# One routed-attention program on eight cores: first norm by tile, maxima in another order, keys loaded from ScalarE's queue

## The chip, the cores and the metric

The program runs on all 8 NeuronCores of one Trainium2 chip; each core does a quarter of a megakernel's two layers for its own 256 rows (half of one of four sequences), with no exchange between cores. The metric is the device time of the slowest core in microseconds (us). Engines are named TensorE (PE), VectorE (DVE), ScalarE (ACT), GpSimd (POOL) and SyncE (SP); PEld is TensorE's weight load.

## The reference

For x of 4 x 512 x 128 and a context of 4 x 32 x 128 (D = 128, 16 heads of 8):

```python
x = x + xattn(layernorm(x), ctx)          # softmax attention over 32 keys, 16 heads
x = x + moe(layernorm(x))                 # 8 experts 128x128, softmax gate, best 2, bias be
x = x + memory(ctx, layernorm(x))         # last 256+256 rows kept, 32 rows compressed by a convolution
x = x + swiglu_moe(layernorm(x))          # 8 experts of 176 hidden units, best 2
```

The attention is `softmax((norm(x) Wq + bq)(ctx Wk + bk)^T / sqrt(8)) (ctx Wv + bv) Wo + bo`, the norm `(x - mean) / sqrt(var + 1e-5)` over the 128 features of a row. The bias part of the first experts is `sum over e of gate[n, e] * be[e, :]`.

## The kernel before, in words

A core's 256 rows are two tiles of 128 rows, TAIL and HEAD; TAIL comes first everywhere (`ORDER`). The whole program is straight-line code, one instruction stream per engine, written out by hand; an engine runs its stream in order, and semaphores (`wait_ge`, `then_inc`) tie the streams together. DMAs are issued in the order in which they stand in a stream: SP's issues x, the keys pack (context transposed, Wk, Wq and their biases in one array), the attention pack and then the large weights; ScalarE's issues one small row of biases.

The first stage, up to about 13 us, is the attention. TensorE first runs 15 matmuls on zeros (`keep_clock`, L683) whose results nobody reads, then the key projection (L689), one more such matmul, and for each tile the transpose of the normalised x (L695) with a filler matmul behind it, then the query projections (L699). ScalarE copies what TensorE makes out of its accumulator banks: the keys (KT_hi, L348), the transposed x (L351) and the queries (q_hi, L354). VectorE makes the first norm (`moments` L429, `variance` L433, `offset` L441, then GpSimd's power L288, then `normalise` L449), the keys spread over heads (K_all_hi, L541) and the low parts of keys and queries; matrix products in full precision are three passes, high x high, low x high and high x low (`three_passes`, L673 to L677).

To keep the exponentials small, the maximum over a head's keys is subtracted: TensorE multiplies each tile's queries with all keys (L704), VectorE reduces that to negated maxima per head (negmax, L554), TensorE transposes them (`maxima_transposed`, L720), ScalarE copies that (negmaxT, L358), and TensorE adds them to the scores (`less_maxima`, L715). The scores are in four chunks of 4 heads x 32 keys, each `scores(c)` and then `less_maxima(c)`; ScalarE takes the exponentials (probsT, L361) and 16 value matmuls (L749) follow. `less_maxima` of any chunk needs both tiles' maxima. The value projection (L726, L729) fills V_aug, which the value matmuls read.

`BY_TILE` names the norms whose GpSimd power is issued tile by tile with a semaphore step for each; in the others one power serves both tiles. Later, the first experts' gates are transposed (L806), copied by ScalarE (gate0T, L386) and multiplied with the expert biases be_pad (L819) while VectorE adds up the mixed experts (L606).

Of the kernel before, what the change touches and what calls it, by code (L numbers as in the profile page):

```python
# [14 lines left out]
def block_program(nc, x_rows, key_pack, bias_rows, attn_pack, ffn0_pack, be, conv_pack, ctx_rows, w13_pack, w2_pack, out):  # L15
# [10 lines left out]
    P = 128  # L26
# [26 lines left out]

    LNS = 4
    NORM = (1, 3)
    BY_TILE = (2, 3)

    PIECES0 = (slice(0, XW // 2), slice(XW // 2, W0))
    PIECES = (slice(0, P * ((NCH + 1) // 2)), slice(P * ((NCH + 1) // 2), EH))
# [10 lines left out]
    with es:  # L70
        def sb(name, shape, dt=f32):
            return es.enter_context(nc.sbuf_tensor(name, shape, dt))
# [4 lines left out]
        def flat(v):  # L77
            names = " ".join("abcd"[:len(v.shape) - 1])
            return v.rearrange(f"p {names} -> p ({names})")
# [28 lines left out]
        attn_in = sb("attn_in", [P, 2 * D])  # L108
        Wv, Wo = [attn_in[:, D * i:D * i + D] for i in range(2)]
        ffn0_in = sb("ffn0_in", [P, W0])  # L110
        be_pad = sb("be_pad", [P, D])
        conv_w = sb("conv_w", [P, CONV, D])
        ctx_pad = sb("ctx_pad", [P, D])
        w13_in = sb("w13_in", [P, 2, EH])
# [47 lines left out]

        scaled, weight = sb("scaled", [P, TILES, E]), sb("weight", [P, TILES, E])
        gate_hilo = sb("gate_hilo", [P, TILES, 2 * E], f32r)
        gate0T = sb("gate0T", [P, S])
        gate1T = sb("gate1T", [P, S], f32r)
        weighted = sb("weighted", [P, TILES, E // 2, D])
        mixed = sb("mixed", [P, TILES, D])
# [77 lines left out]
        def cols(t):  # L246
            return slice(P * t, P * t + P)
# [7 lines left out]
        @block.sync  # L255
        def _(sp):
            sp.dma_start(flat(x[:, :, :]), x_rows).then_inc(ld_x, 16)
            sp.dma_start(keys_in[:, :], key_pack).then_inc(ld_keys, 16)
            sp.dma_start(attn_in[:, :], attn_pack).then_inc(ld_attn, 16)
            sp.dma_start(ffn0_in[:, :], ffn0_pack).then_inc(ld_ffn0, 16)  # L260
            sp.dma_start(w13_in[:, 0, :], w13_pack[:, 0:EH]).then_inc(ld_w1, 16)
            sp.dma_start(w13_in[:, 1, :], w13_pack[:, EH:2 * EH]).then_inc(ld_w3, 16)
            sp.dma_start(flat(conv_w[:, :, :]), conv_pack).then_inc(ld_conv, 16)
            sp.dma_start(w2_in[:, :], w2_pack).then_inc(ld_w2, 16)

            sp.wait_ge(pads_zeroed, 2)
            sp.dma_start(be_pad[0:E, :], be).then_inc(ld_be, 16)
            sp.dma_start(ctx_pad[0:CTX, :], ctx_rows).then_inc(ld_ctx, 16)

            sp.wait_ge(yT_ready, 1)  # L270
            sp.dma_start(out, yT[:, :]).then_inc(stored, 16)
            sp.wait_ge(stored, 16)

        @block.gpsimd
        def _(pool):
            own = [0]

            def link(ins):

                own[0] += 1  # L280
                ins.then_inc(pool_step, 1)
                pool.wait_ge(pool_step, own[0])

            def deviation(k):

                for n, at in enumerate([slice(t, t + 1) for t in ORDER] if k in BY_TILE else [slice(0, TILES)]):
                    pool.wait_ge(var_ready[k], n + 1)
                    pool.tensor_tensor(rstd[:, k, at], var_eps[:, k, at], minus_half[:, at], ALU.pow).then_inc(rstd_ready[k], 1)  # L288

            pool.memset(minus_half[:, :], -0.5)  # L290
            link(pool.memset(diagonals[:, :], 0.0))
            pool.affine_select(out=diagonals[:, :], in_=diagonals[:, :], compare_op=ALU.not_equal, fill=1.0, base=P - CTX,
                               pattern=[[-1, 2 * P]], channel_multiplier=1).then_inc(ident_ready, 1)
            pool.memset(ones[:, :], 1.0).then_inc(ones_ready, 1)
            pool.memset(be_pad[:, :], 0.0).then_inc(pads_zeroed, 1)
            pool.memset(ctx_pad[:, :], 0.0).then_inc(pads_zeroed, 1)
            pool.memset(convZ[:, :, :], 0.0).then_inc(convZ_zeroed, 1)
            link(pool.memset(place_conv[:, :], 0.0))
            pool.memset(place_conv[0:1, P - COMP:P], 1.0).then_inc(places_ready, 1)
            deviation(0)  # L300

            pool.wait_ge(masks_ready, 2)
            pool.wait_ge(KT_lo, 1)
            pool.tensor_tensor(K_all[lo][:, :, :],
                               KT_p[lo][:, :].bitcast(f32).unsqueeze(1).broadcast_to([P, H, NKEY]),
                               head_mask[:, :].unsqueeze(2).broadcast_to([P, H, NKEY]), ALU.mult
                               ).then_inc(K_all_lo_ready, 1)
            pool.wait_ge(ffn0_hi_late, 1)
            pool.tensor_tensor(ffn0_p[lo][:, PIECES0[1]], ffn0_in[:, PIECES0[1]], ffn0_p[hi][:, PIECES0[1]].bitcast(f32),  # L309
                               ALU.subtract).then_inc(ffn0_lo, 1)  # L310
            deviation(1)
            pool.wait_ge(w1_negated, len(PIECES))
            pool.dma_start(w1_p[lo][:, :], w13_pack[:, 0:EH], accum_op=ALU.add).then_inc(w1_lo, 16)
            pool.wait_ge(w3_negated, len(PIECES))
            pool.dma_start(w3_p[lo][:, :], w13_pack[:, EH:2 * EH], accum_op=ALU.add).then_inc(w3_lo, 16)
            deviation(2)
            deviation(3)

        @block.scalar
        def _(act):  # L320
# [11 lines left out]
            def exponentials(k):  # L332
                act.wait_ge(below_ready[k], 1)
                act.activation(flat(ex[k][:, :, :]), flat(below[k][:, :, :]), ACT.Exp).then_inc(ex_ready[k], 1)

            act.wait_ge(seed_ready, 1)

            act.activation(scratch[:, 0:1], scratch[:, 1:2], ACT.Exp)
# [38 lines left out]
            for t in ORDER:  # L377
                act.wait_ge(expert_psum, 2 * turn(t))
                for e in range(DVE_E, E):
                    act.activation(weighted[:, t, e - DVE_E, :], ps_experts[t][1][:, D * (e - E // 2):D * (e - E // 2) + D],  # L380
                                   ACT.Copy, scale=weight[:, t, e:e + 1]).then_inc(weighted_ready, 1)
                if turn(t) == 1:

                    act.wait_ge(gateT_zeroed, 1)
                    act.wait_ge(gateT_psum[0], 1)
                    act.activation(gate0T[0:E, :], ps_gate0T[0:E, 0:S], ACT.Copy).then_inc(gateT_ready[0], 1)  # L386
            for at in PIECES:
                high_part(w1_p, w13_in[:, 0, :], at, w1_hi)
            act.wait_ge(convZ_psum, 1)
# [24 lines left out]
        def _(dve):  # L414
# [8 lines left out]
            def after(n):  # L423
                dve.wait_ge(dve_step, n)
# [3 lines left out]
            def moments(k, v, t):  # L428
                return step(dve.bn_stats(bn[:, k, t, :], v))  # L429

            def variance(k, t, made):
                after(made)
                return step(dve.bn_aggr(mean_var[:, k, t, :], bn[:, k, t, :]))  # L433
# [6 lines left out]
            def offset(k, tiles):  # L440
                dve.tensor_scalar(var_eps[:, k, tiles], mean_var[:, k, tiles, 1], EPS, None, ALU.add).then_inc(var_ready[k], 1)  # L441
# [88 lines left out]
            dve.tensor_copy(V_aug[:, :, :, DK:VW].rearrange("p c h a -> p c (h a)"),  # L530
                            key_head_mask[:, :].unsqueeze(1).broadcast_to([P, NC4, H4]))
            dve.wait_ge(ld_x, 16)
            made = {t: moments(0, x[:, t, :], t) for t in ORDER}
            done = {t: variance(0, t, made[t]) for t in ORDER}
            after(done[ORDER[-1]])
            offset(0, slice(0, TILES))
            normalise(0, x[:, TAIL, :], TAIL)
            normalise(0, x[:, HEAD, :], HEAD)
            dve.wait_ge(masks_ready, 2)
# [129 lines left out]
        def _(pe):  # L669
# [9 lines left out]
            def keep_clock(free_bank, n):  # L679


                for _ in range(n):
                    pe.matmul(free_bank[:, 0:S], idle_operand[:, 0:P], idle_operand[:, :], start=True, stop=True)  # L683
# [3 lines left out]
            keep_clock(bank[1], 15)  # L687
            pe.wait_ge(ld_keys, 16)
            pe.matmul(ps_keys[:, 0:NKEY], Wk, ctxT, start=True, stop=True).then_inc(k_psum, 1)  # L689
            keep_clock(bank[1], 1)  # L690

            pe.wait_ge(ident_ready, 1)
            for t in ORDER:
# [8 lines left out]
            for t in ORDER:  # L702
                pe.wait_ge(q_hi, turn(t))
                pe.matmul(ps_max[t][:, :], q_p[hi][:, cols(t)], flat(K_all[hi][:, :, :]), start=True, stop=True  # L704
                          ).then_inc(max_psum, 1)

            pe.wait_ge(K_all_lo_ready, 1)
            pe.wait_ge(q_lo, TILES)
# [12 lines left out]

            scores(0)
            maxima_transposed(TAIL)
            pe.wait_ge(ones_ready, 1)
            pe.wait_ge(ld_rows, 16)
            pe.matmul(ps_values[:, 0:D], ones[:, :], bv, start=True, stop=False)  # L726
            pe.wait_ge(ld_attn, 16)
            pe.wait_ge(heads_ready, 1)
            pe.matmul(ps_values[:, 0:D], flat(ctxT_heads[:, :, :]), Wv, start=False, stop=True).then_inc(v_psum, 1)  # L729

            maxima_transposed(HEAD)
            scores(1)
            pe.wait_ge(head_rows_ready, 1)
            pe.wait_ge(maxT_ready, TILES)
            less_maxima(0)
            less_maxima(1)
            scores(2)
            less_maxima(2)
            pe.wait_ge(V_ready, 1)
            scores(3)  # L740
# [61 lines left out]
            experts(HEAD, 0)  # L802
            experts(HEAD, 1)
            pe.wait_ge(gate_ready[0], 1)
            for t in range(TILES):
                last = pe.transpose(ps_gate0T[0:E, cols(t)], gate[0][:, t, :], ident)  # L806
            last.then_inc(gateT_psum[0], 1)


            pe.wait_ge(ld_be, 16)  # L810
            def add_weighted(t):
                for e in range(DVE_E, E):
                    pe.wait_ge(weighted_ready, (E - DVE_E) * (turn(t) - 1) + e - DVE_E + 1)
# [2 lines left out]
                return last  # L816

            def add_gated_bias(t):
                return pe.matmul(ps_mix[t][:, 0:D], gate0T[:, cols(t)], be_pad[:, :], start=(t == HEAD), stop=(t == TAIL))  # L819

            add_weighted(TAIL)
            pe.wait_ge(gateT_ready[0], 1)
# [157 lines left out]
```

## Time and profile before

| what | us |
|---|---|
| timed runs, slowest core | 46.84 and 47.73, median 47.28 |
| the profiled execution's own time | 46.57 |
| its span on core 3, the slowest | 44.8 |
| spans of the eight cores | 44.2 to 44.8 |
| TensorE busy | 40.4 (90%) |
| VectorE, ScalarE, GpSimd busy | 30.6, 22.7, 9.9 |

The span is the time from the first to the last instruction of a core; the execution's own time has the start and the end around it. A busy share is an average over stages with different limits: TensorE's 90% holds filler matmuls too. Times inside the trace count from the start of the span.

### The profile page before, as it was taken

What the parts mean: (1) busy time and instruction counts of PE and PEld (TensorE: products, weight loads), DVE (VectorE), ACT (ScalarE), POOL (GpSimd) and SP (SyncE); (2) the same over time, 40 slices, a digit from 0 to 9 for tenths busy, and PEclk for the clock granted to TensorE, in tenths of its full rate; (3) what the DMA queues carried; (4) which work ended last, traced back from release to release, by engine and by line L of the source; (5) the groups of instructions that cost most, each with busy time, mean ns of one, the idle gap of its engine ahead of it and who ended that gap; (6) DMA issues with size and microseconds to landing.
All of it is one profiled execution on the core that took longest, in us unless ns stands there. A gap on an engine that the chain in (4) does not pass through costs nothing.

```text
span 44.8 us, 815 instructions; the slowest of 8 cores (44.2 to 44.8 us)
## 1 busy us (share of the span) xinstructions
PE 40.4 (90%) x262; PEld 36.1 (81%) x262; DVE 30.6 (68%) x132; ACT 22.7 (51%) x57; POOL 9.9 (22%) x23
## 2 busy tenths in 40 slices
PE   0999998999999999999999998999999999999600
PEld 0999994679998779888997984999999999998200
DVE  2882664979244788999887797894559997667000
ACT  3942246047963729639993924279853333330300
POOL 4856017000092029540033344000000000000000
PEclk9999999999999999999999999999999999999999
DMA  0397899998996000669999980000000000000011
GB/s 0 91 237 66 241 294 316 282 337 243 326 312 239 35 15 0 50 70 186 224 201 196 206 161 0 0 0 0 0 7 0 15 0 0 0 0 0 0 56 61
DMA packets 1638, 5.00 MB, mean 112 GB/s; under 512 B 201, under 2 KB 738, under 8 KB 1634
## 3 DMA queue, kind: packets, MB, share of 16 engines
q1 hardware_dynamic: 1344, 3.51, 27.9%
q0 software_dynamic: 288, 1.44, 18.0%
q8 instruction: 2, 0.03, 0.3%
q14 instruction: 2, 0.02, 0.1%
q10 hardware_dynamic: 2, 0.00, 0.0%
HBM read 4.82 MB, written 0.13 MB: 111 GB/s over the span
## 4 chain that ended last, share of the span: by engine, by line
PE 66%; DVE 19%; issue 4%; ACT 2%; POOLq 1%; POOL 1%; DVEq 0%
PE bank L893 11%; PE bank L683 11%; PE bank L673 8%; PE bank L677 7%; PE bank L674 7%; DVE mixed L606 5%; PE bank L749 4%; DVE bn L429 3%; PE bank L699 2%; PE bank L704 2%; PE bank L715 2%; PE bank L776 1%; DVE xc L437 1%; DVE x L612 1%; DVE xn L449 1%
## 5 line engine op out<-in xcount | busy, mean ns | idle before, releaser
L683 PE MATMUL bank<-idle_operand 128*128 128x256 f32 x32 | 7.6, 385 | 1.2 <-DVE idle_operand L514 1.2
L673 PE MATMUL bank<-x1T_hi,w_hi 128*128 128x256 f32 x22 | 7.4, 337 | 0.0
L683 PEld LDWEIGHTS bank<-idle_operand 128*128 128x128 f32 x32 | 6.3, 269 | 1.2 <-DVE idle_operand L514 1.2
L677 PE MATMUL bank<-x1T_lo,w_hi 128*128 128x256 f32 x22 | 6.3, 287 | 0.0
L402 ACT ACTIVATE silu_h<-bank 128x256 f32<-128x256 f32 x11 | 4.0, 377 | 4.6 <-PE bank L677 4.6
L674 PE MATMUL bank<-x1T_hi,w_lo 128*128 128x256 f32 x22 | 6.2, 281 | 0.0
L653 DVE TENSOR_TENSOR gated<-bank,silu_h 128x256 f32<-128x256 f32 x11 | 4.6, 417 | 2.1 <-ACT silu_h L402 2.1
L893 PE MATMUL bank<-hidden,w_in 128*128 128x256 f32 x22 | 5.8, 384 | 0.0
L288 POOL TENSOR_TENSOR rstd<-var_eps,minus_half 128x1 f32<-128x1 f32 (+1 forms) x6 | 3.6, 603 | 9.2 <-DVE var_eps L441 9.2
L659 DVE TENSOR_TENSOR hidden<-bank,gated 128x256 f32<-128x256 f32 x11 | 4.5, 413 | 0.5 <-PE bank L910 0.5
L673 PEld LDWEIGHTS bank<-x1T_hi,w_hi 128*128 128x128 f32 x22 | 4.1, 188 | 0.2
L674 PEld LDWEIGHTS bank<-x1T_hi,w_lo 128*128 128x128 f32 x22 | 4.2, 189 | 0.1
L677 PEld LDWEIGHTS bank<-x1T_lo,w_hi 128*128 128x128 f32 x22 | 4.1, 188 | 0.0
L893 PEld LDWEIGHTS bank<-hidden,w_in 128*128 128x128 f32 x22 | 3.7, 189 | 0.3
L325 ACT ACTIVATE w_lo<-w_in 128x768 fp32r<-128x768 f32 (+1 forms) x4 | 3.0, 781 | 0.0
L322 ACT ACTIVATE w_hi<-w_in 128x768 fp32r<-128x768 f32 (+1 forms) x4 | 2.9, 777 | 0.0
L380 ACT ACTIVATE weighted<-bank,weight 128x128 f32<-128x128 f32 x8 | 2.2, 355 | 0.9 <-DVE weight L503 0.9
L309 POOL TENSOR_TENSOR ffn_lo<-ffn_in,ffn_hi 128x528 fp32r<-128x528 f32 x1 | 1.3, 1301 | 4.9 <-ACT ffn_hi L322 4.9
L814 PE MATMUL bank<-weighted,diagonals 128*128 128x128 f32 x16 | 2.1, 275 | 0.0
L429 DVE BATCH_NORM_STATS2 bn<-bank 128x6 f32<-128x128 f32 x4 | 1.2, 298 | 1.3 <-PE bank L766 0.8
L814 PEld LDWEIGHTS bank<-weighted,diagonals 128*128 128x128 f32 x16 | 1.9, 192 | 0.0
L749 PE MATMUL bank<-V_aug,probsT 128*128 128x36 f32 x16 | 1.9, 274 | 0.0
(166 smaller groups left out, 88.9 us busy)
## 6 DMA issues: line engine op xcount, KB each, us to landing
w_in<-w_pack SPq DMA_DIRECT2D x3, 704.0 KB, 9.7
w_lo<-w_pack POOLq DMA_DIRECT2D x2, 704.0 KB, 7.9
ffn_in<-ffn_pack SPq DMA_DIRECT2D x1, 520.0 KB, 6.2
conv_w<-conv_pack SPq DMA_DIRECT2D x1, 256.0 KB, 10.3
keys_in<-key_pack SPq DMA_DIRECT2D x1, 145.0 KB, 2.4
x<-x_rows SPq DMA_DIRECT2D x1, 128.0 KB, 2.0
attn_in<-attn_pack SPq DMA_DIRECT2D x1, 128.0 KB, 3.4
out<-yT SPq DMA_DIRECT2D x1, 128.0 KB, 1.8
```

What stands on the lines that cost most here:

```text
L288: pool.tensor_tensor(rstd[:, k, at], var_eps[:, k, at], minus_half[:, at], ALU.pow).then_inc(rstd_ready[k], 1)
L325: act.activation(low[:, at], whole[:, at], ACT.Copy, scale=-1.0).then_inc(ready, 1)
L402: act.activation(silu_h[:, c, :], h_bank(c, 0), ACT.Silu).then_inc(silu_ready, 1)
L653: dve.tensor_tensor(gated[:, c, :], h_bank(c, 1), silu_h[:, c, :], ALU.mult).then_inc(gated_ready, 1)
L659: dve.tensor_tensor(hidden[:, c, :], ps_gate, gated[:, c, :], ALU.mult).then_inc(hidden_ready, 1)
L673: pe.matmul(o, lhs[hi], rhs[hi], start=start, stop=False)
L674: pe.matmul(o, lhs[lo], rhs[hi], start=False, stop=False)
L677: return pe.matmul(o, lhs[hi], rhs[lo], start=False, stop=stop)
L683: pe.matmul(free_bank[:, 0:S], idle_operand[:, 0:P], idle_operand[:, :], start=True, stop=True)
L749: last = pe.matmul(ps_pv[t][:, at:at + H4 * VW], probsT[:, c, cols(t)], flat(V_aug[:, c, :, :]), start=True, stop=True)
L814: last = pe.matmul(ps_mix[t][:, 0:D], ident, weighted[:, t, e - DVE_E, :], start=(t == TAIL and e == DVE_E), stop=(t == HEAD and e == E - 1))
L893: last = pe.matmul(ps_y[:, 0:S], w2_in[:, P * c:P * c + P], hidden[:, c, :], start=False, stop=(c == NCH - 1))
```

## The change

Five edits go together. (1) The first norm (number 0) joins `BY_TILE`, and VectorE's stream runs TAIL's variance and offset ahead of HEAD's; GpSimd takes two powers of one column each. (2) The filler matmul behind the key projection goes. (3) TensorE's order in the maxima: the value projection comes directly behind the products for the maxima, `scores(1)` ahead of HEAD's transpose, and `scores(2)` ahead of the three first subtractions. (4) The keys pack is issued from ScalarE's queue, as its first instruction, instead of SP's second. (5) The two tiles' gates are transposed together (16 rows) and meet a be_pad of two halves, loaded by two DMAs.

```diff
-    BY_TILE = (2, 3)
+    BY_TILE = (0, 2, 3)
...
-            sp.dma_start(keys_in[:, :], key_pack).then_inc(ld_keys, 16)
...
-            sp.dma_start(be_pad[0:E, :], be).then_inc(ld_be, 16)
+            for t in range(TILES):
+                sp.dma_start(be_pad[E * t:E * t + E, t, :], be).then_inc(ld_be, 16)
...
+            act.dma_start(keys_in[:, :], key_pack).then_inc(ld_keys, 16)
             act.wait_ge(seed_ready, 1)
...
-            made = {t: moments(0, x[:, t, :], t) for t in ORDER}
-            done = {t: variance(0, t, made[t]) for t in ORDER}
-            after(done[ORDER[-1]])
-            offset(0, slice(0, TILES))
+            made, done = {}, {}
+            made[TAIL] = moments(0, x[:, TAIL, :], TAIL)
+            done[TAIL] = variance(0, TAIL, made[TAIL])
+            made[HEAD] = moments(0, x[:, HEAD, :], HEAD)
+            after(done[TAIL])
+            offset(0, slice(TAIL, TAIL + 1))
+            done[HEAD] = variance(0, HEAD, made[HEAD])
+            after(done[HEAD])
+            offset(0, slice(HEAD, HEAD + 1))
...
-            keep_clock(bank[1], 1)
...
+            pe.matmul(ps_values[:, 0:D], ones[:, :], bv, start=True, stop=False)
+            pe.matmul(ps_values[:, 0:D], flat(ctxT_heads[:, :, :]), Wv, start=False, stop=True).then_inc(v_psum, 1)
...
             scores(0)
             maxima_transposed(TAIL)
+            scores(1)
             maxima_transposed(HEAD)
-            scores(1)
+            scores(2)
             less_maxima(0)
             less_maxima(1)
-            scores(2)
             less_maxima(2)
...
-            for t in range(TILES):
-                last = pe.transpose(ps_gate0T[0:E, cols(t)], gate[0][:, t, :], ident)
-            last.then_inc(gateT_psum[0], 1)
+            pe.transpose(ps_gate0T[0:TILES * E, 0:P], flat(gate[0][:, :, :]), ident).then_inc(gateT_psum[0], 1)
```

TensorE's stream from the last product for the maxima to the last score chunk, before (L704 makes the maxima, L673 to L677 a score chunk, L720 a transpose of maxima, L726 and L729 the value projection, L715 a subtraction):

```order
L704 MATMUL bank<-K_all_hi,q_hi 128x512 [waits q_hi_s]
L673 MATMUL bank<-q_hi,K_all_hi 128x256 [waits q_lo_s,K_all_lo_ready]
...
L720 MATMUL bank<-diagonals,negmax 16x128 [waits negmax_ready]
L726 MATMUL bank<-rows,ones 128x128 [waits ld_rows,ones_ready]
L729 MATMUL bank<-attn_in,ctxT_heads 128x128 [waits heads_ready,ld_attn]
L720 MATMUL bank<-diagonals,negmax 16x128 [waits negmax_ready]
L673 MATMUL bank<-q_hi,K_all_hi 128x256
...
L715 MATMUL bank<-negmaxT,head_rows 128x256 [waits maxT_ready,head_rows_ready]
L715 MATMUL bank<-negmaxT,head_rows 128x256
L673 MATMUL bank<-q_hi,K_all_hi 128x256
```

The same stretch now (the line numbers of the changed file are some 6 higher: L709 the maxima, L679 to L683 a score chunk, L732 a transpose of maxima, L714 and L717 the value projection, L727 a subtraction):

```order
L709 MATMUL bank<-K_all_hi,q_hi 128x512 [waits q_hi_s]
L714 MATMUL bank<-rows,ones 128x128 [waits ld_rows,ones_ready]
L717 MATMUL bank<-attn_in,ctxT_heads 128x128 [waits heads_ready,ld_attn]
L679 MATMUL bank<-q_hi,K_all_hi 128x256 [waits q_lo_s,K_all_lo_ready]
...
L732 MATMUL bank<-diagonals,negmax 16x128 [waits negmax_ready]
L679 MATMUL bank<-q_hi,K_all_hi 128x256
...
L732 MATMUL bank<-diagonals,negmax 16x128 [waits negmax_ready]
L679 MATMUL bank<-q_hi,K_all_hi 128x256
...
L727 MATMUL bank<-negmaxT,head_rows 128x256 [waits maxT_ready,head_rows_ready]
L727 MATMUL bank<-negmaxT,head_rows 128x256 x2
```

The value projection has moved up behind the maxima, each transpose of maxima now has one score chunk ahead of it, and the third chunk stands ahead of the first subtraction, the one that waits for ScalarE.

VectorE's stream of the first norm, before and then now (BN_STATS is `moments`, BN_AGGR `variance`, the TENSOR_SCALAR to var_eps `offset`):

```order
L429 BN_STATS bn<-x 128x6 [waits ld_x]
L429 BN_STATS bn<-x 128x6
L433 BN_AGGR mean_var<-bn 128x2 [waits dve_step] x2
L441 TENSOR_SCALAR var_eps<-mean_var 128x2 [waits dve_step]
L449 TENSOR_SCALAR xn<-x,mean_var,rstd 128x128 [waits rstd_ready0] x2
```

```order
L430 BN_STATS bn<-x 128x6 [waits ld_x]
L434 BN_AGGR mean_var<-bn 128x2 [waits dve_step]
L430 BN_STATS bn<-x 128x6
L442 TENSOR_SCALAR var_eps<-mean_var 128x1 [waits dve_step]
L434 BN_AGGR mean_var<-bn 128x2 [waits dve_step]
L442 TENSOR_SCALAR var_eps<-mean_var 128x1 [waits dve_step]
L450 TENSOR_SCALAR xn<-x,mean_var,rstd 128x128 [waits rstd_ready0] x2
```

TAIL's offset now goes out with HEAD's statistics ahead of it and HEAD's variance behind it.

## Rows read from the trace of the kernel before

**Rows 1.** The page's chain of work that ended last, by engine.

```profile
PE 66%; DVE 19%; issue 4%; ACT 2%; POOLq 1%; POOL 1%; DVEq 0%
```

**Rows 2.** Chain in order of time, core 3: start us, us, what.

```profile
1.18 3.57 PE bank L683 x15
4.75 0.27 PE bank L689 x2
5.02 0.37 PE bank L683
...
16.74 0.35 PE bank L683 x3
...
19.81 2.16 DVE mixed L606 x8
```

**Rows 3.** View of the cores: span and mean granted TensorE clock.

```profile
core 1: 44.6 us, clock 1.000
...
core 3: 44.8 us, clock 1.000
...
core 6: 44.2 us, clock 1.000
```

**Rows 4.** Timeline of core 3, last row core 6: start us, us, engine, line, operation.

```profile
9.25 0.27 PE L720 MATMUL bank<-diagonals,negmax 128*16 128x128 f32 x1
9.97 0.47 PE L715 MATMUL bank<-negmaxT,head_rows 128*128 128x256 f32 x2
10.28 0.28 PE L673 MATMUL bank<-q_hi,K_all_hi 128*128 128x256 f32 x1
10.37 1.45 ACT L361 ACTIVATE probsT<-bank 128x256 f32<-128x256 f32 x4 [0.54 <-PE bank L715]
10.64 0.28 PE L715 MATMUL bank<-negmaxT,head_rows 128*128 128x256 f32 x1
11.23 1.87 PE L749 MATMUL bank<-V_aug,probsT 128*128 128x36 f32 x16
...
10.71 1.87 PE L749 MATMUL bank<-V_aug,probsT 128*128 128x36 f32 x16
```

**Rows 5.** Timeline of core 3: the first norm, then the third norm's first tile.

```profile
2.79 0.49 DVE L429 BATCH_NORM_STATS2 bn<-x 128x6 f32<-128x128 f32 x2
4.53 0.60 DVE L449 TENSOR_SCALAR xn<-x,mean_var,rstd 128x128 f32<-128x128 f32 x2 [0.83 <-POOL rstd L288]
...
22.38 0.29 DVE L429 BATCH_NORM_STATS2 bn<-x 128x6 f32<-128x128 f32 x1
23.17 0.57 POOL L288 TENSOR_TENSOR rstd<-var_eps,minus_half 128x1 f32<-128x1 f32 x1 [3.58 <-DVE var_eps L441]
23.77 0.35 DVE L449 TENSOR_SCALAR xn<-x,mean_var,rstd 128x128 f32<-128x128 f32 x1
```

**Rows 6.** Timeline: HEAD's transpose on core 3, then four rows of core 1.

```profile
5.62 0.41 PE L695 MATMUL bank<-diagonals,xn 128*128 128x128 f32 x1
...
3.13 0.49 DVE L429 BATCH_NORM_STATS2 bn<-x 128x6 f32<-128x128 f32 x2 [0.47 <-DMA x<-x_rows]
4.87 0.60 DVE L449 TENSOR_SCALAR xn<-x,mean_var,rstd 128x128 f32<-128x128 f32 x2 [0.84 <-POOL rstd L288]
5.37 0.45 PE L695 MATMUL bank<-diagonals,xn 128*128 128x128 f32 x1
5.82 0.41 PE L695 MATMUL bank<-diagonals,xn 128*128 128x128 f32 x1
```

**Rows 7.** DMA issues, KB and us to landing; above them the keys' issue.

```profile
1.19 0.42 SPq L258 DMA_DIRECT2D keys_in<-key_pack  x1
...
keys_in<-key_pack SPq DMA_DIRECT2D x1, 145.0 KB, 2.4
x<-x_rows SPq DMA_DIRECT2D x1, 128.0 KB, 2.0
```

**Rows 8.** Busy times by stretch, core 3; after PEclk DMA share, GB/s.

```profile
2.24:3.36 1.12, 1.12 (x7) 1.12 (x7) 0.99 (x7) 0.51 (x1) 0.66 (x3) 1.00 1.40 236
```

More of the change, by code:

```diff
@@ L110, in block_program @@
         ffn0_in = sb("ffn0_in", [P, W0])
-        be_pad = sb("be_pad", [P, D])
+        be_pad = sb("be_pad", [P, TILES, D])
         conv_w = sb("conv_w", [P, CONV, D])
@@ L164, in block_program @@
         gate_hilo = sb("gate_hilo", [P, TILES, 2 * E], f32r)
-        gate0T = sb("gate0T", [P, S])
+        gate0T = sb("gate0T", [P, P])
         gate1T = sb("gate1T", [P, S], f32r)
@@ L294, in _ @@
             pool.memset(ones[:, :], 1.0).then_inc(ones_ready, 1)
-            pool.memset(be_pad[:, :], 0.0).then_inc(pads_zeroed, 1)
+            pool.memset(be_pad[:, :, :], 0.0).then_inc(pads_zeroed, 1)
             pool.memset(ctx_pad[:, :], 0.0).then_inc(pads_zeroed, 1)
@@ L385, in _ @@
                     act.wait_ge(gateT_psum[0], 1)
-                    act.activation(gate0T[0:E, :], ps_gate0T[0:E, 0:S], ACT.Copy).then_inc(gateT_ready[0], 1)
+                    act.activation(gate0T[0:TILES * E, :], ps_gate0T[0:TILES * E, 0:P], ACT.Copy).then_inc(gateT_ready[0], 1)
             for at in PIECES:
@@ L705, in _ @@
                           ).then_inc(max_psum, 1)
+            pe.wait_ge(ones_ready, 1)
+            pe.wait_ge(ld_rows, 16)
+            pe.matmul(ps_values[:, 0:D], ones[:, :], bv, start=True, stop=False)
+            pe.wait_ge(ld_attn, 16)
+            pe.wait_ge(heads_ready, 1)
+            pe.matmul(ps_values[:, 0:D], flat(ctxT_heads[:, :, :]), Wv, start=False, stop=True).then_inc(v_psum, 1)
             pe.wait_ge(K_all_lo_ready, 1)
@@ L723, in _ @@
             maxima_transposed(TAIL)
[L724 to L729, printed above, removed]
+            scores(1)
             maxima_transposed(HEAD)
-            scores(1)
+            scores(2)
             pe.wait_ge(head_rows_ready, 1)
@@ L804, in _ @@
             pe.wait_ge(gate_ready[0], 1)
-            for t in range(TILES):
-                last = pe.transpose(ps_gate0T[0:E, cols(t)], gate[0][:, t, :], ident)
-            last.then_inc(gateT_psum[0], 1)
-            pe.wait_ge(ld_be, 16)
+            pe.transpose(ps_gate0T[0:TILES * E, 0:P], flat(gate[0][:, :, :]), ident).then_inc(gateT_psum[0], 1)
+            pe.wait_ge(ld_be, 16 * TILES)
             def add_weighted(t):
@@ L818, in add_gated_bias @@
             def add_gated_bias(t):
-                return pe.matmul(ps_mix[t][:, 0:D], gate0T[:, cols(t)], be_pad[:, :], start=(t == HEAD), stop=(t == TAIL))
+                return pe.matmul(ps_mix[t][:, 0:D], gate0T[:, :], be_pad[:, t, :], start=(t == HEAD), stop=(t == TAIL))
             add_weighted(TAIL)
```

## The prediction

> **What bounds the kernel now.** I read the chain of waits first, to see which engine the end hangs on: TensorE has 66% of it, VectorE 19% [rows 1]. Then I read its pieces in the first 12 us, where everything that the change touches by more than a tenth of a microsecond lies. There the chain is TensorE in an unbroken line: 15 filler matmuls until 4.75 us, the key projection (0.27), one more filler (0.37), and at 5.39 the transpose of TAIL's normalised x [rows 2]. So up to here the profiled core waits for TensorE's own queue, filler included, and not for data. The filler pieces are 3.57 / 15 = 0.24 us each here and 0.35 / 3 = 0.12 each at 16.74 [rows 2]: TensorE starts at its 1.2 GHz level and is at 2.4 GHz later, although the granted-clock column says 1.00 throughout. The cores view says what the others do: core 3 is the slowest, core 1 is 0.2 behind it, core 6 0.6 [rows 3].
>
> Does time won early reach the end? Core 3 starts the 16 value matmuls at 11.23, core 6 at 10.71 [rows 4], 0.52 apart; they end 0.6 apart [rows 3]. Half a microsecond early passes to the end, so I count what the change does up to those matmuls and nothing after.
>
> **The change, part by part.**
>
> *Order of the maxima (gain).* Now the scores of chunk 2, three matmuls, stand between the second subtraction of the maxima and the third: they start at 10.28 and the third subtraction at 10.64, so 0.36 [rows 4]. The change puts them ahead of the first subtraction. Cover: between the transpose of HEAD's maxima at 9.25 and the first subtraction at 9.97 [rows 4] TensorE waits for ScalarE's copy of that transpose; in these 0.72 us it computes one score chunk today (0.36) and will again compute one, the next. The value projection moves from between the two transposes of maxima to ahead of the first scores; that is the same work in the same stretch, 0. Without the cover the term would be 0. Who is late next: the exponentials. The first starts 0.40 after the first subtraction (10.37 against 9.97) and the four take 1.45, 0.36 each [rows 4], so the first is there 0.76 after it; the value matmuls would be ready 1.26 - 0.36 = 0.90 after it (11.23 against 9.97 now). TensorE still ends last, by 0.14, and its 1.87 for the 16 is longer than the 1.45. Term: **-0.36**.
>
> *Filler behind the key projection removed (gain, bounded by data).* It frees 0.37 of TensorE [rows 2], which is the most this end of the kernel can give.
>
> *First norm by tile (gain for TAIL, slight loss for HEAD).* Now statistics to normalised TAIL is 4.53 - 2.79 = 1.74 us, and HEAD starts 0.60 - 0.35 = 0.25 behind: 1.99 [rows 5]. By tile, as the third norm already goes, statistics to GpSimd's power is 23.17 - 22.38 = 0.79 and the normalisation starts 0.60 later, 1.39 [rows 5]. Here HEAD's statistics are queued in the middle of TAIL's chain on VectorE; two take 0.49 where one takes 0.29 [rows 5], of which I let 0.11 fall on the path: TAIL at 1.50, so 0.24 earlier. HEAD's power stands behind TAIL's (0.57 [rows 5]) on GpSimd: HEAD at 1.50 + 0.57 = 2.07, so **0.08 later**. GpSimd's zeroing of be_pad, twice as wide, also stands ahead of the powers; it lies in GpSimd's wait for VectorE and costs 0. HEAD counts more than TAIL: both tiles' queries, their low parts and the two reductions of the maxima run behind one another, and HEAD's come last. From the start of a normalisation to its transpose it is 5.37 - 4.87 = 0.50 us where TensorE is waiting [rows 6]. With x in place as now, HEAD's transpose on core 3 can start at 2.79 + 2.07 + 0.50 = 5.36 against 5.62 now [rows 6]: 0.26 of the 0.37 is usable.
>
> *Keys from ScalarE's queue beside x (the unknown).* What it is to bring is not needed: the projection that reads the keys stands behind the 15 fillers until 4.75 [rows 2], and the keys land at 1.19 + 2.4 = 3.6 us [rows 7]. ScalarE's table load starts behind the issue of that DMA (0.42 on SP [rows 7]), and so do its first copies; the chain does not pass ScalarE there, so 0, and it could cost that 0.42 at most. SP's later loads are issued one place earlier; the chain waits for none of them now, so 0 again. But x and keys now ask for the 16 DMA engines at the same moment, and in the stretch in which x lands their busy share is 1.40 [rows 8], so there is nothing spare. How much later x lands no row shows directly. Lower bound 0: x stays SP's first DMA. A gain is excluded, since x is issued no sooner. Upper bound: keys first and x behind them, so x lands where keys land now, 3.6 - 2.79 = 0.8 later. Shared evenly, both are through when the keys would be if issued 0.45 sooner, 3.6 - 0.45 = 3.15, which is 0.35 after x's 2.79. Of the three the last is nearest to a row (the keys' 2.4 against x's 2.0 beside it [rows 7]); I take **0.35**. Then HEAD's transpose on core 3 is at 5.36 + 0.35 = 5.71 against 5.62, so +0.09; on core 1, where x comes at 3.13 and nothing of filler binds, it is 3.13 + 2.07 + 0.50 + 0.35 = 6.05 against 5.82 [rows 6], +0.23, and core 1 has 0.2 in hand [rows 3]. Term for filler, norm and keys together: **+0.09**, between -0.26 and +0.54.
>
> The row on the DMA engines is to be set beside a rule of the Trainium skill, DMA: Bandwidth & Descriptors, section Issuing engines are not separate DMA queues: transfers started by different engines run on the same 16 DMA engines and interleave, and starting them from several saves only the issuing time. By that rule x lands later, as taken here (46.5 us); if each queue had a path of its own, x would land as now (46.2 us, the first rival).
>
> *Gates transposed in one piece.* One transpose fewer on TensorE, about 0.1 us, and smaller copies and zeroings; the expert biases come by two small DMAs where SP has nothing else to do. At that place the chain runs over VectorE's eight mixing steps, 19.81 to 21.97 [rows 2], whose length does not change: 0. Were that cover gone, it would give 0.1.
>
> Sum: -0.36 + 0.09 = -0.27, about **-0.3 us**.
>
> **The rivals.** (1) *x lands as now.* For it: x is SP's first issue in both. Against: the full DMA share. Then -0.26 - 0.36 = -0.62. (2) *Keys go first.* ScalarE is free at the same moment as SP, and either may be first. Then +0.54 - 0.36 = +0.18. (3) *Slower: TensorE's clock rises later.* On core 3 TensorE ran without a gap from 1.18 to 5.39 [rows 2] and came to the 2.4 GHz spacing only after that (three matmuls in 0.36 at 10.28 [rows 4]). The removed filler opens a gap: key projection done at 5.02 [rows 2], first transpose at 2.79 + 0.35 + 1.50 + 0.50 = 5.14 on core 3 and 5.48 on core 1. If for want of that work the clock on one core is still at 1.2 GHz until the first subtraction, then 4 value-projection matmuls, 9 of scores and 2 transposes at 0.12 each take 15 x 0.12 = 1.8 us more, less the 0.36 of TensorE's spare in that stretch: +1.4, in all -0.3 + 1.4 = +1.1. It decides when the rise comes later than about 8 us; a rise half way costs half. For it: TensorE works less in the stretch before the rise than it does now. Against: on core 1 TensorE already waits for normalised x (its transpose comes the bare 0.50 after it [rows 6]), and core 1 is faster than core 3.
>
> **How the numbers follow.** The profiled execution took 46.57 us (span 44.8 and 1.8 around it); the two timed runs 46.84 and 47.73, their median 47.28. The profiled one is the lowest of three, so I set the sum against the middle one, 46.84: forecast 46.5 us (46.3 on the profiled one), rival 1 46.2, rival 2 47.0, rival 3 47.9. Chances: forecast 0.45, rival 1 0.25, rival 2 0.12, rival 3 0.18. The range is 45.9 (rival 1 on the profiled execution) to 47.6 (a rise of the clock that comes between the two cases). A measurement of this kernel tells a difference of about 2%, 0.94 us, from no change. Faster by that needs rival 1 and something more: 0.14. Slower needs rival 3: 0.16. Within: 0.70.
>
> **What would show it.** Right, if the first statistics of x start 0.3 to 0.4 later than on the same core now, HEAD's normalisation starts about 2.07 after them, and from the first subtraction of maxima to the value matmuls it is 0.9 instead of 1.26. Rival 1: statistics at the old time. Rival 2: statistics after the copy of the keys. Rival 3: scores spaced 0.2 and not 0.12 on the slowest core. Wrong altogether, if the value matmuls wait for exponentials, or if the time after them changes by more than 0.2.

## The result, and the profile after

The changed kernel takes 47.83 us in the median of 11 runs (47.28 to 48.7), the kernel before 47.13 in the median of 10 taken with it. The ratio is 1.0227, 95% interval 1.0176 to 1.0278: **slower by 2.3%, about 1.06 us**, where 46.5 (45.9 to 47.6) was forecast. (The ratios here and below leave out runs over 1.5% above the fastest of their kernel, which are nearly half of those of the kernel before, so they differ from the ratios of the medians, here 1.015.)

The profiled execution took 47.81 us. The view of the cores answers [rows 3]:

```profile
core 0: 45.4 us, clock 1.000
...
core 4: 46.0 us, clock 1.000
core 5: 44.1 us, clock 1.000
core 6: 44.1 us, clock 1.000
...
```

Two cores, 5 and 6, end at 44.1, as early as the best of before. The six others end at 45.4 to 46.0, 1.3 to 1.9 later. The loss is on some cores, so it can be read by setting a slow core beside a quick one of the same execution.

The chain of core 4, one of the three slowest (start us, us, what), begins with a piece that the chain before did not have:

```profile
0.74 2.90 DMA x<-x_rows
3.66 0.31 DVE bn L430
4.49 0.56 POOL rstd L288
5.08 0.36 DVE xn L450
5.57 0.44 PE bank L700
```

The first 3.6 us are now the load of x, where [rows 2] showed TensorE's own queue. Why x is late stands in the issues and landings (timeline of core 4, then the page's DMA view with KB and us to landing, against [rows 7]):

```profile
0.73 0.41 ACTq L336 DMA_DIRECT2D keys_in<-key_pack  x1
0.74 0.39 SPq L257 DMA_DIRECT2D x<-x_rows  x1
...
keys_in<-key_pack ACTq DMA_DIRECT2D x1, 145.0 KB, 3.1
x<-x_rows SPq DMA_DIRECT2D x1, 128.0 KB, 2.9
```

Asked for 0.01 us apart, both land at 3.6 to 3.8 on this core: x takes 2.9 us instead of the 2.0 of [rows 7]. Over the eight cores x's first statistics start at 3.53 to 3.95, before at 2.79 to 3.13.

Then the timeline of TensorE and its neighbours, core 4 first (start us, us, engine, line, operation; the bracket is idle time before and what ended it):

```profile
4.55 0.47 PE L695 MATMUL bank<-keys_in 128*128 128x32 f32 x2
5.57 0.44 PE L700 MATMUL bank<-diagonals,xn 128*128 128x128 f32 x1 [0.55 <-DVE xn L450]
7.72 1.19 PE L709 MATMUL bank<-K_all_hi,q_hi 128*128 128x512 f32 x2
9.78 0.41 PE L680 MATMUL bank<-q_hi,K_all_lo 128*128 128x256 f32 x1
9.99 0.41 PE L683 MATMUL bank<-q_lo,K_all_hi 128*128 128x256 f32 x1
11.14 0.28 PE L680 MATMUL bank<-q_hi,K_all_lo 128*128 128x256 f32 x1
11.25 0.28 PE L683 MATMUL bank<-q_lo,K_all_hi 128*128 128x256 f32 x1
11.63 0.59 PE L727 MATMUL bank<-negmaxT,head_rows 128*128 128x256 f32 x3
12.52 0.68 PE L754 MATMUL bank<-V_aug,probsT 128*128 128x36 f32 x5
```

The same lines on core 5, one of the two quick ones:

```profile
4.55 0.47 PE L695 MATMUL bank<-keys_in 128*128 128x32 f32 x2
5.43 0.30 PE L700 MATMUL bank<-diagonals,xn 128*128 128x128 f32 x1 [0.41 <-DVE xn L450]
7.14 0.86 PE L709 MATMUL bank<-K_all_hi,q_hi 128*128 128x512 f32 x2
8.40 0.28 PE L680 MATMUL bank<-q_hi,K_all_lo 128*128 128x256 f32 x1
8.52 0.28 PE L683 MATMUL bank<-q_lo,K_all_hi 128*128 128x256 f32 x1
9.81 0.59 PE L727 MATMUL bank<-negmaxT,head_rows 128*128 128x256 f32 x3
10.72 1.90 PE L754 MATMUL bank<-V_aug,probsT 128*128 128x36 f32 x16
```

Neighbouring score passes on core 4 start 9.99 - 9.78 = 0.21 apart, the spacing of the fillers at the 1.2 GHz level; from 11.14 it is 0.11, the 2.4 GHz level. On core 5 it is 0.12 at 8.40 already. Core 5 was there earlier still: its first transpose takes 0.30 us where core 4's takes 0.44, and the filler behind it 0.36 against 0.56. So core 5 was at the higher level by 5.5 us and core 4 not before 10, though the clock column says 1.000 for both. Their first transposes are 0.14 apart, their value matmuls 1.80: 0.44 of the difference arises up to the products for the maxima (2.15 against 1.71 us), 1.24 from there to the first subtraction (3.91 against 2.67). What follows is as before: from the first value matmul to the end it is 33.5 us on core 4 (46.0 - 12.52) and 33.6 on core 3 before (44.8 - 11.23).

Theory A, then: the keys' load beside x makes x late; TensorE, which could go on at 4.83 (experiment 2 shows a matmul start there), idles until x is normalised; and the idling holds its clock at the lower level for microseconds more. Theory B: x is late, and that alone, passed on, is the loss. Theory C: the missing filler by itself, or the new order of the maxima, costs the time.

### The profile page after: what moved, and what is told of

It is laid out like the page before. It is cut to its first block, busy times and chain, and to the rows that moved or that the text cites. A ratio compares the mean times of both kernels' runs of the same rounds, so it can differ in the third digit from the quotient of the medians.

```text
span 46.0 us, 814 instructions; the slowest of 8 cores (44.1 to 46.0 us)
## 1 busy us (share of the span) xinstructions
PE 41.1 (89%) x260; PEld 37.0 (80%) x260; DVE 30.9 (67%) x133; ACT 22.3 (49%) x57; POOL 10.4 (23%) x24
## 3 DMA queue, kind: packets, MB, share of 16 engines
HBM read 4.83 MB, written 0.13 MB: 108 GB/s over the span
## 4 chain that ended last, share of the span: by engine, by line
PE 72%; DVE 7%; DMA 6%; issue 3%; POOL 2%; ACT 1%; POOLq 1%
PE bank L896 11%; PE bank L679 10%; PE bank L683 9%; PE bank L680 9%; DMA x<-x_rows 6%; PE bank L817 4%; PE bank L754 4%; PE bank L709 3%; POOL rstd L288 2%; DVE bn L430 2%; PE bank L704 2%; PE bank L689 2%; PE bank L727 2%; PE bank L700 2%; PE bank L781 1%
## 5 line engine op out<-in xcount | busy, mean ns | idle before, releaser
L679 PE MATMUL bank<-x1T_hi,w_hi 128*128 128x256 f32 x22 | 7.4, 336 | 0.0
L683 PE MATMUL bank<-x1T_lo,w_hi 128*128 128x256 f32 x22 | 6.3, 287 | 0.0
L679 PEld LDWEIGHTS bank<-x1T_hi,w_hi 128*128 128x128 f32 x22 | 4.1, 189 | 0.2
L683 PEld LDWEIGHTS bank<-x1T_lo,w_hi 128*128 128x128 f32 x22 | 4.1, 188 | 0.0
L579 DVE RECIPROCAL rden<-bank 128x16 f32<-128x16 f32 x2 | 0.5, 252 | 2.6 <-PE bank L754 2.6
```

Of the source, the lines that this page charges most:

```text
L679: pe.matmul(o, lhs[hi], rhs[hi], start=start, stop=False)
L683: return pe.matmul(o, lhs[hi], rhs[lo], start=False, stop=stop)
```

## The experiments

**1. Keys back in SP's queue, behind x; all else as changed.**

```diff
+            sp.dma_start(keys_in[:, :], key_pack).then_inc(ld_keys, 16)   # SP, second
-            act.dma_start(keys_in[:, :], key_pack).then_inc(ld_keys, 16)  # ACT, first
```

> The changed kernel with the keys pack back in SP's queue, second behind x; all else as changed. Theory A (x comes late because the keys share the DMA engines, and in the wait for x TensorE idles, so that its clock rises some microseconds later): x's first statistics are back at 2.8 to 3.1 us (3.5 to 3.95 in the changed kernel), the first transpose follows the key projection within 0.2 to 0.4 us, scores are spaced 0.12 on all cores, the value matmuls start at 10.4 to 10.9, and the time is 0.4 to 0.6 us under the kernel before (ratio 0.987 to 0.992). Theory B (x is late, but the lateness alone, by dependence, is the loss): statistics as in A; time also under before. Theory C (the missing filler or the new order of the maxima costs the time, not the keys): six of eight cores keep scores at 0.2 spacing and the time stays near 1.02 of before.

Measured: 45.98 us (45.77 to 46.14, 6 runs), ratio **0.987** (0.984 to 0.990). Core 1, the slowest of the profiled execution (44.3 us), in the same view as above:

```profile
3.23 0.30 DVE L430 BATCH_NORM_STATS2 bn<-x 128x6 f32<-128x128 f32 x1 [0.32 <-DMA x<-x_rows]
5.25 0.45 PE L700 MATMUL bank<-diagonals,xn 128*128 128x128 f32 x1
8.49 0.28 PE L680 MATMUL bank<-q_hi,K_all_lo 128*128 128x256 f32 x1
8.61 0.28 PE L683 MATMUL bank<-q_lo,K_all_hi 128*128 128x256 f32 x1
10.87 1.90 PE L754 MATMUL bank<-V_aug,probsT 128*128 128x36 f32 x16
```

x is back (2.74 to 3.33 over the cores), scores are 0.12 apart, and on no core does the timeline mark an idle stretch of TensorE ahead of the first transpose. One line moved back turns 2.3% slower into 1.3% faster. Theory C falls: the filler is missing here too, and the order is the new one.

**2. Four fillers behind the key projection; keys stay on ScalarE's queue, x stays late.**

```diff
             pe.matmul(ps_keys[:, 0:NKEY], Wk, ctxT, start=True, stop=True).then_inc(k_psum, 1)
+            keep_clock(bank[1], 4)
```

> The changed kernel with four filler matmuls behind the key projection, where before had one and the changed kernel none; x still late, keys from ScalarE's queue. Theory A: TensorE is busy until about 5.7 us, the clock rises by 7.5 us on nearly all cores, scores are spaced 0.12, from the last product for the maxima to the first subtraction it is 2.3 us as on the two quick cores of the changed kernel (3.0 to 3.4 on the others), and the time falls by 0.8 to 1.5 us to about that of before (ratio 0.99 to 1.00). Theory B: the loss is x's lateness, so the time stays at 1.02 of before or grows by what the fillers delay TAIL's transpose (0.1 to 0.2).

Measured: 46.65 us (46.55 to 47.0, 10 runs), ratio **1.0006** (0.998 to 1.003). Core 7, the slowest:

```profile
3.62 0.29 DVE L430 BATCH_NORM_STATS2 bn<-x 128x6 f32<-128x128 f32 x1 [0.71 <-DMA x<-x_rows]
4.83 1.20 PE L689 MATMUL bank<-idle_operand 128*128 128x256 f32 x4
5.83 0.41 PE L701 MATMUL bank<-diagonals,xn 128*128 128x128 f32 x1
8.96 0.28 PE L680 MATMUL bank<-q_hi,K_all_lo 128*128 128x256 f32 x1
9.07 0.28 PE L683 MATMUL bank<-q_lo,K_all_hi 128*128 128x256 f32 x1
11.34 1.91 PE L755 MATMUL bank<-V_aug,probsT 128*128 128x36 f32 x16
```

Over the cores x's statistics start at 3.64 in the mean, against 3.68 in the changed kernel, and the first transpose comes even later here than on core 4 there (5.83 against 5.57), yet scores are 0.11 apart and the value matmuls come 1.2 us sooner. Matmuls whose results nobody reads give back 2.2 points of the ratio, about 1.0 us. Theory B falls as the whole account. What stays between this and the first experiment, 1.4 points or 0.6 us, is x's lateness passed on, with what the four fillers themselves delay.

**3. The kernel before, keys from ScalarE's queue, nothing else.**

> The kernel before with one edit: the keys pack from ScalarE's queue as its first instruction, not from SP's as second. Theory A: x's statistics start at 3.5 to 3.9 us instead of 2.8 to 3.1; with the norm of both tiles in one the first transpose comes about 2.2 us later, at 5.8 to 6.1; the one filler ends at 5.2, so TensorE idles 0.6 to 0.9 us; the clock rises late on most cores; with the order of the maxima as before there is no gain to set against it: time 1.02 to 1.04 of before. Theory B: the same lateness of x, the clock as before, and the time 0.6 to 0.8 us longer (1.013 to 1.017).

Measured: 48.16 us (4 runs), ratio **1.0318** (1.028 to 1.036). This edit alone costs 1.5 us, more than the whole change; that is in theory A's range and above theory B's. The one filler that this kernel keeps does not help it. Its trace adds something that theory A did not have. On cores 1, 2 and 5 the clock was up before the gap (the filler behind the projection takes 0.36 us there). TensorE then idles 1.06, 0.92 and 1.43 us ahead of the first transpose, and the clock falls again: core 1's granted clock is 1.00 until 6.5 us and 0.50 from 8 to 11. The view of the cores shows this as 0.963, 0.958 and 0.963. On core 0, also up, 0.53 us of idling did no such harm.

**4. The kernel before with the order of the maxima alone.**

> The kernel before with the order of the maxima alone: value projection directly behind the maxima, scores of chunk 1 ahead of HEAD's transpose of maxima, scores of chunk 2 ahead of the first subtraction. Theories A and B alike: from the first subtraction to the value matmuls 0.90 us instead of 1.26, all else in place, time 0.3 to 0.4 us shorter (ratio about 0.992). Theory C: no gain or a loss.

Measured: ratio **0.9951** (0.9925 to 0.9976), so -0.23 us, between 0.1 and 0.35. In the timeline of core 2 the first subtraction and the value matmuls stand 0.90 apart, as forecast:

```profile
9.97 0.59 PE L722 MATMUL bank<-negmaxT,head_rows 128*128 128x256 f32 x3
...
10.87 1.91 PE L749 MATMUL bank<-V_aug,probsT 128*128 128x36 f32 x16
```

**5. Keys back in SP's queue, and the one filler behind the key projection back too.**

> The changed kernel with the keys pack back in SP's queue behind x, and with the one filler behind the key projection back as well: before, with the order of the maxima, the first norm by tile and the gates in one piece. Theory A: with x in time there is next to nothing for the filler to fill, so it costs what it delays TAIL's transpose, 0 to 0.3 us: 46.0 to 46.3, ratio 0.987 to 0.993; if the filler still holds the clock for a core, the runs scatter less than without it. Theory C (the filler is what matters): clearly faster than the same kernel without it (under 0.985).

Measured: ratio 0.9891 (0.982 to 0.996; 46.06 to 47.83 over 7 runs). With x in time the filler brings nothing that can be measured, and the scatter is not smaller: four of the seven runs took 47.2 to 47.8. In the kept trace one core is late, core 2, and there the keys came at 4.97: the idle stretch (0.21 us) lies ahead of the projection, where the filler behind it cannot fill it.

**6. Keys from ScalarE's queue, but behind its first activation in program order.**

> The changed kernel with the keys pack still from ScalarE's queue, but issued behind ScalarE's first activation and not as its first instruction. If it is the moment of the issue (keys asked for together with x), x's statistics are back at 2.8 to 3.2 us and the time is 46.0 to 46.4 (ratio 0.985 to 0.995), as with the keys in SP's queue, as long as the keys land before 4.5. If it is the second queue as such that slows x, the statistics stay at 3.5 or later and the time above 1.01.

Measured: ratio **1.0299** (1.020 to 1.040). My first alternative missed. The trace shows why (timeline of core 4):

```profile
0.74 0.38 SPq L257 DMA_DIRECT2D x<-x_rows  x1
1.19 0.39 ACTq L339 DMA_DIRECT2D keys_in<-key_pack  x1
3.74 0.29 DVE L430 BATCH_NORM_STATS2 bn<-x 128x6 f32<-128x128 f32 x1 [0.97 <-DMA x<-x_rows]
4.92 0.64 PE L695 MATMUL bank<-keys_in 128*128 128x32 f32 x2 [0.16 <-DMA keys_in<-key_pack]
```

The keys are issued at 1.19, the moment at which SP issued them before [rows 7]. Still x's statistics start at 3.58 to 3.74 on four of eight cores, where experiment 1 has 2.74 to 3.33, and on five cores the projection waits 0.16 to 0.69 us for the keys. Two of the five cores that are late (1 and 5) have x nearly in time, at 3.33 and 3.28, and late keys. So issuing the keys half a microsecond later is not the cure; the same load at the same time in SP's own queue does not delay x like this.

**7. The kernel before without the filler behind the key projection.**

> The kernel before without the filler behind the key projection, nothing else. Theory A: the first transpose waits for the norm of both tiles (5.0 to 5.4 us), so TensorE idles 0.2 to 0.5 us where the filler stood; the path is set by the norm on most cores, so no gain there; the clock may rise late on a core now and then: ratio 0.995 to 1.015. Theory C (the missing filler is the loss): ratio near 1.02 and scores at 0.2 spacing on most cores.

Measured: ratio 0.9982 (0.995 to 1.002): no difference that the ratio shows. In the kept trace, of an execution of 47.83 us, the clock rises late on two cores all the same (6 and 7, TensorE idle for 0.65 and 0.50 us ahead of the first transpose), as theory A allowed for.

**8. The kernel before with the first norm by tile.**

> The kernel before with the first norm by tile, nothing else. TAIL is normalised 0.3 us sooner after x's statistics (1.42 instead of 1.74), HEAD 0.05 sooner (1.94 against 1.99), and the filler behind the key projection still stands ahead of the first transpose: time 0 to 0.2 us shorter, ratio 0.995 to 1.000.

Measured: ratio 0.9988 (0.993 to 1.005): no difference.

**9. Keys in SP's queue, x in time, but only 11 fillers ahead of the key projection.**

```diff
-            keep_clock(bank[1], 15)
+            keep_clock(bank[1], 11)
```

> The kernel of the first experiment (keys back in SP's queue) with 11 fillers ahead of the key projection instead of 15: x in time, but TensorE done with the projection near 4.0 and idle until the first transpose near 4.8 to 5.2. Theory A (the gap holds the clock down): x's statistics at 2.8 to 3.2, yet scores at 0.2 spacing and the clock's rise after 9 us on several cores, time 1.01 to 1.03 of before, some 1.2 us above the kernel with 15. Theory B (only the late x costs time): as with 15 fillers, 0.985 to 0.99 of before.

Measured: ratio **1.0212** (1.017 to 1.026), 3.4 points above the same kernel with 15. On all eight cores the clock rises late: their products for the maxima take 1.19 us, as on core 4 of the changed kernel. Core 7 shows it with x early:

```profile
2.83 0.29 DVE L430 BATCH_NORM_STATS2 bn<-x 128x6 f32<-128x128 f32 x1
4.17 0.64 PE L695 MATMUL bank<-keys_in 128*128 128x32 f32 x2 [0.28 <-DMA keys_in<-key_pack]
4.73 0.45 PE L700 MATMUL bank<-diagonals,xn 128*128 128x128 f32 x1
9.80 0.41 PE L680 MATMUL bank<-q_hi,K_all_lo 128*128 128x256 f32 x1
10.66 0.41 PE L680 MATMUL bank<-q_hi,K_all_lo 128*128 128x256 f32 x1
12.04 1.35 PE L754 MATMUL bank<-V_aug,probsT 128*128 128x36 f32 x11
```

The first transpose is at 4.73, half a microsecond earlier than on core 1 of the first experiment, and the value matmuls at 12.04, 1.2 later than there; a score pass recurs after 0.86 us, which is 0.46 on core 5 of the changed kernel. Four matmuls of nothing less, and an early start ends late. The gap is not quite where I expected it: the keys land later than I took, so on core 7 it lies ahead of the projection (0.28 us); over the cores the idle stretches ahead of the first transpose are 0.28 to 0.84, on some before and on some behind the projection. This is the gap without the late x, the counterpart of the second experiment.

**10. 13 fillers ahead of the projection and 3 behind it, keys in SP's queue.**

> The kernel of the first experiment with 13 fillers ahead of the key projection and 3 behind it (15 and 0 there): the projection at 4.1 instead of 4.55 where the keys have landed, TensorE without a gap until 5.0. Theory A: the clock never rises late, the first transpose is where the norm lets it (4.9 to 5.3), time 45.9 to 46.2, ratio 0.985 to 0.990, with little scatter between runs. Theory B: the same time, and no less scatter.

Measured: ratio 1.0158 (1.009 to 1.023). A miss for my reckoning of where the gap is: on core 3 the projection stands at

```profile
4.95 0.63 PE L695 MATMUL bank<-keys_in 128*128 128x32 f32 x2 [0.63 <-DMA keys_in<-key_pack]
```

In the kept traces with SP's queue the keys, issued at 1.2, take 2.2 to 4.3 us, so they land anywhere between 3.4 and 5.5, not at 3.6. With two fillers less the gap opens ahead of the projection, and the three behind it come too late: cores 1 and 3, which wait 0.71 and 0.63 for the keys, get the higher level late and end at 45.6 and 46.2; the other six wait 0.27 at most and end by 44.4. The fillers are 16 here, one more than in experiment 1, so it is not their number that decides.

**11. 17 fillers ahead of the projection, keys in SP's queue.**

> The kernel of the first experiment (keys back in SP's queue, no filler behind the projection) with 17 fillers ahead of the key projection instead of 15, so that keys that land as late as 4.98 open no gap. Theory A: the projection at 4.98 on every core, no late rise of the clock (all scores at 0.12 spacing), the first transpose at 5.2 to 5.4, 0.1 to 0.3 us behind the kernel with 15 where that has no gap: 46.1 to 46.4, ratio 0.988 to 0.994, little scatter. Theory B: no difference to 15 but the 0.1 to 0.3 us, and the same scatter.

Measured: 46.2 us (46.07 to 46.45), ratio **0.9913** (0.988 to 0.995), as forecast: in the kept trace no late rise on any core, at the price of 0.2 us.

**12. The first experiment's kernel once more.**

> The kernel of the first experiment once more: the changed kernel with the keys pack in SP's queue behind x. Theory A: x in time, so 45.8 to 46.2 where the keys land before 4.55 on all cores (ratio 0.985 to 0.992), and now and then a run near 47.5 where they do not.

Measured: ratio **0.9867** (0.984 to 0.990), 46.03 us in the median of 6 runs, one of which took 47.7, as forecast for now and then. It beats both kernels, twice.

Put together, the fourteen kept traces have 112 cores. On 31 of them the products for the maxima take 0.97 us or more, 1.19 on most, against 0.69 to 0.87 on the other 81. Each of the 31 has an idle stretch of TensorE, 0.16 to 1.43 us long, marked ahead of its first transpose; none of the 63 cores without such a stretch is among them. Of the 49 cores with one, 18 are not among the 31, and on these the first transpose already takes 0.27 to 0.36 us: the clock was up by then. On 28 of the 31 it takes 0.41 to 0.45, at the lower level; the other three are the cores of experiment 3 on which the clock fell.

## Why the prediction was wrong, point by point

*Order of the maxima: right.* 0.90 from the first subtraction to the value matmuls was forecast and is 0.90; on its own it gave 0.1 to 0.35 us of the 0.36.

*First norm by tile: right for TAIL, a small miss for HEAD.* From x's statistics on core 4 TAIL's normalisation starts 1.42 us later (1.50 forecast, 1.74 before), HEAD's 1.94 (2.07 forecast, 1.99 before), a little sooner and not later; by itself it moves nothing that can be measured.

*Keys beside x: the step that failed first.* I took 0.35 us for x's delay; it is 0.5 to 0.9 core by core, 0.7 in the mean (3.68 against 2.99). The upper bound of 0.8 was nearer. The 0.35 came from sharing the bytes evenly as if both loads still ended at 3.15; on core 4 they end at 3.6 to 3.8, so asking for both at once did not bring the pair home earlier at all. The Trainium skill (DMA: Bandwidth & Descriptors, Issuing engines are not separate DMA queues) states that transfers started by different engines interleave on the same 16 engines and that a second issuing engine saves only the issuing. The trace agrees with that in direction: x takes 2.9 us to land instead of 2.0, and the keys, issued 0.46 us sooner, land no sooner.

*Filler removed: the step that failed with it, and the dearer one.* I booked the removed filler as a gain bounded by data, put TensorE's wait between the key projection and the first transpose at 0.1 to 0.5 us, and gave the sum no term for the clock. Counted to the same ends, the wait is 0.41 to 0.84. What that cost can be read by setting core 4 beside the slowest core of before, core 3:

```profile
5.19 0.41 PE L695 MATMUL bank<-diagonals,xn 128*128 128x128 f32 x1
7.31 0.83 PE L704 MATMUL bank<-K_all_hi,q_hi 128*128 128x512 f32 x2
```

The first transpose comes 0.38 later (5.57 against 5.19). From there to the products for the maxima it takes as long as before (2.15 against 2.12). From these to the first subtraction it takes 3.91 against 2.66 (9.97 [rows 4] - 7.31): 1.25 us more, at the lower clock, which the sum had at nothing. From the first subtraction to the value matmuls it is 0.37 less. With the late x alone the sum would have come to about zero (0.38 - 0.37); the clock makes it a loss.

The third rival described this late rise: it was given 47.9 us, and the median is 47.83. Its price, 1.4 from the maxima to the first subtraction, compares with the 1.25; that the total fits as closely is partly luck, as its delay of x was half of what came. I gave it 0.18 where six cores of eight show it. I argued against it from core 1, where TensorE waited for x before as well and was not slow. That wait was 0.18 us (its first transpose at 5.37 [rows 6], core 3's at 5.19 behind the same filler), and says nothing on one of 0.4 to 0.8.

The two steps are one fault. I set the delay of x and the freed filler off against each other as times on one path, and did not ask what the gap that both open together does to the clock, except in the rival, where I took the gap from the small value of the delay instead of from its bound.

*What stays open.* The runs show that the idle gap decides (experiments 2 and 9), and the traces suggest that it matters whether the clock is already up when the gap comes. They do not show how long a gap is harmless: cores with like gaps rise at different times, in the changed kernel between 9 and 11 us and in experiment 9 between 8 and 12. The gates in one piece were not run alone. Nor do the runs show why a load from a second queue delays x more than the same load behind it in the same queue; experiment 6 only shows that it does, also when issued 0.45 us later.

## What to carry to other kernels

A load that is not on the critical path is better kept behind the one that is, in the same queue: here, asking for both at once from two engines delivered neither sooner and made the urgent one late. Filler matmuls that nobody reads must be judged by what could open a gap around them, late loads included: against 15 ahead of the projection, 11 cost this kernel 3.4 points of the ratio, 13 ahead and 3 behind 2.9, and 17 only 0.4. When a change has a part that may make an input late, price every other part again with that input late.

## What the hardware showed that I had not expected

A late first rise of TensorE's clock is not seen in the clock column: the view of the cores gives 1.000 for cores on which matmuls stand 0.21 apart until beyond 10 us, and only the spacing of equal matmuls tells it (0.21 against 0.11 to 0.12). A fall behind a rise is seen there, as 0.96 in experiment 3. And once missed, the higher level came late by microseconds, not by a few tenths: before, the first score pass, at 7.5 to 8.1 us, takes 0.36 on all eight cores, which is the higher level; six cores of the changed kernel are still at the lower one at about 8.5. So a gap of under a microsecond cost up to 1.7 us on a core against one that had risen (1.80 between the value matmuls of cores 4 and 5, less the 0.14 by which the first transposes differ), and 1.25 against the slowest core of before. The keys' landing also varies far more than one trace shows, 3.4 to 5.5 us with the same issue.
